# Causal attention: keys widened to 8 head slots, scores on 64x64 array tiles, and the expert weights' low halves moved to GpSimd

**Profile.** One profiled execution on the slowest core, in us unless ns is written; L12 is line 12 of the kernel. 1 busy time (PEld: TensorE's weight loads), 2 busy tenths in 40 slices (PEclk: granted clock), 3 DMA queues, 4 the chain that ended last, 5 costly groups with the idle time before them and its releaser, 6 DMA issues.

```text
span 416.1 us, 8327 instructions; the slowest of 8 cores (410.8 to 416.1 us)
## 1 busy us (share of the span) xinstructions
PE 326.7 (79%) x2701; PEld 225.0 (54%) x2735; DVE 297.8 (72%) x696; ACT 258.5 (62%) x676; POOL 203.7 (49%) x225
## 2 busy tenths in 40 slices
PE   1869989840389999805779999999999999989652
PEld 1445555730257777602446667666676776756531
DVE  3499988779549777624577776778888887775564
ACT  1346765551346666303689897897979798876332
POOL 4733775244533432045756565766667555430230
PEclk9997999755599999965899999999999999999885
DMA  6311322355212134100000000000000000000000
GB/s 179 137 49 49 97 55 88 96 133 187 27 38 53 52 53 39 33 25 8 13 0 15 2 13 2 14 1 16 2 8 13 2 8 1 2 8 3 6 6 21
DMA packets 12224, 16.16 MB, mean 39 GB/s; under 512 B 1955, under 2 KB 9254, under 8 KB 12182
## 3 DMA queue, kind: packets, MB, share of 16 engines
q1 hardware_dynamic: 9718, 12.53, 10.1%
q0 software_dynamic: 1248, 2.56, 3.8%
q10 hardware_dynamic: 1216, 0.53, 0.5%
HBM read 13.05 MB, written 2.56 MB: 38 GB/s over the span
## 4 chain that ended last, share of the span: by engine, by line
PE 47%; ACT 16%; issue 12%; DVE 12%; POOL 9%; DMA 3%; ACTq 0%; another core or an unknown queue 0%; POOLq 0%; DVEq 0%
PE bank L1284 4%; ACT probs L1100 4%; POOL perceiver_rnorm L1062 4%; PE bank L843 4%; PE bank L844 4%; PE bank L1321 4%; PE bank L845 3%; ACT perceiver_q_diag L1085 3%; PE bank L535 3%; PE bank L871 2%; PE bank L1242 2%; PE bank L1211 2%; PE bank L1222 2%; POOL attention_k_wide L432 2%; ACT perceiver_squares L1111 2%
## 5 line engine op out<-in xcount | busy, mean ns | idle before, releaser
L1062 POOL TENSOR_TENSOR perceiver_rnorm<-perceiver_square_sums,half_pow 128x8 f32<-128x8 f32 x48 | 82.9, 1736 | 42.7 <-DVE perceiver_square_sums L1205 42.3
L1205 DVE TENSOR_REDUCE perceiver_square_sums<-perceiver_squares 128x8 f32<-128x512 f32 x48 | 31.5, 681 | 32.8 <-ACT perceiver_squares L1111 29.0
L1100 ACT ACTIVATE probs<-bank,perceiver_neg_peak 128x128 f32<-128x128 f32 x128 | 45.4, 372 | 0.4
L823 POOL DMA_INDIRECT experts_rows_blk<-z_out,row_of x23 | 22.2, 964 | 38.4 <-PE bank L853 26.0
L1321 PE MATMUL bank<-perceiver_kT,perceiver_q_diag 128*128 128x128 f32 x256 | 35.4, 281 | 3.9 <-ACT probs L1100 3.3
L1184 DVE SCALAR_TENSOR_TENSOR perceiver_qk_n<-perceiver_rnorm,bank 128x512 f32<-128x512 f32 x48 | 31.8, 680 | 8.4 <-POOL perceiver_rnorm L1062 8.4
L1111 ACT ACTIVATE perceiver_squares<-bank 128x512 f32<-128x512 f32 x48 | 27.7, 617 | 14.3 <-PE bank L1212 14.3
L1211 PE MATMUL bank<-w_l,perceiver_z_h 128*128 128x512 bf16 x80 | 31.6, 395 | 4.4 <-POOL perceiver_z_l L1056 2.6
L1321 PEld LDWEIGHTS bank<-perceiver_kT,perceiver_q_diag 128*128 128x128 f32 x256 | 31.1, 191 | 7.1 <-issue 6.3
L432 POOL TENSOR_TENSOR attention_k_wide<-attention_kT,head_mask 128x2048 f32<-128x2048 f32 x8 | 28.9, 3610 | 3.8 <-ACT attention_qT L505 3.7
L1212 PE MATMUL bank<-w_h,perceiver_z_l 128*128 128x512 bf16 x77 | 30.5, 396 | 0.0
(11 more groups left out here) (250 smaller groups left out, 908.8 us busy)
## 6 DMA issues: line engine op xcount, KB each, us to landing
attention_raw<-split_w SPq DMA_DIRECT2D x16, 480.0 KB, 3.7
sorted_y<-experts_rows_blk SPq DMA_DIRECT2D x23, 64.0 KB
ternary_raw<-tern_w SPq DMA_DIRECT2D x1, 768.0 KB, 5.2
z_out<-z_rows SPq DMA_DIRECT2D x8, 64.0 KB, 2.5
perceiver_w_out<-perc_out SPq DMA_DIRECT2D x1, 512.0 KB
out<-xres SPq DMA_DIRECT2D x8, 64.0 KB, 1.5
experts_rows_blk<-z_out,row_of POOLq DMA_INDIRECT x23
ctx_rows<-ctx ACTq DMA_DIRECT2D x1, 320.0 KB, 6.3
```

The costliest lines, as they stand in the source:

```text
L1062: pool.tensor_tensor(rnorm[:, b], square_sums[:, b], c.half_pow[:, 0:8], ALU.pow).then_inc(rnorm_done, 1)
L1100: act.activation(probs[:, b, u], ps_s[:, u * P:(u + 1) * P], ACT.Exp, bias=neg_peak[:, b, u:u + 1], accum_out=sums[:, b, u:u + 1]).then_in ...
L1205: dve.reduce_sum(square_sums[:, b], squares[:, b].rearrange("p (h d) -> p h d", d=D1), AX.X).then_inc(reduced, 1)
```

**Starting point.**

- median of 3 runs: 416.84 us (415.09 to 418.25)
- profiled execution: 417.95 us, span of its slowest core 416.1 us
- spans of the eight cores: 410.8 to 416.1 us, granted TensorE clock 0.896 to 0.915
- busy shares of the span: PE 79%, DVE 72%, ACT 62%, POOL 49%
- 40 to 50 us (attention): PE 10.00, DVE 9.66, ACT 7.84, POOL 6.04 us busy, PE clock 1.00
- 60 to 70 us (attention): PE 9.19, DVE 7.75, ACT 6.84, POOL 5.50 us busy, PE clock 1.00
- 80 to 90 us (attention's last steps): PE 7.17, DVE 6.43, ACT 3.32, POOL 2.91 us busy, PE clock 0.50
- 90 to 100 us (routing): PE 0.49, DVE 8.97, ACT 3.23, POOL 7.53 us busy, PE clock 0.50

**Reference program.**

```python
def _L0_xattn_ref(q, k, v, wq, bq, wk, bk, wv, bv, wo, bo):
    qh, kh, vh = (proj(q, wq, bq), proj(k, wk, bk), proj(v, wv, bv))
    score = jnp.einsum('bhtd,bhsd->bhts', qh, kh) / jnp.sqrt(jnp.float32(n_d))
    causal = jnp.tril(jnp.ones((T, T), bool))
    score = jnp.where(causal, score, -jnp.inf)
    attn = jax.nn.softmax(score, axis=-1)
    out = jnp.einsum('bhts,bhsd->bhtd', attn, vh)
    out = out.transpose(0, 2, 1, 3).reshape(B, T, D)
    return jnp.einsum('btd,ed->bte', out, wo) + bo
...
x = x + jnp.tanh(g_xattn[0]) * _L0_xattn_ref(_layernorm(x, axis=-1), ctx_1024, ctx_1024, ...)
x = x + jnp.tanh(g_ffn[0]) * _L0_ffn_ref(_layernorm(x, axis=-1), ...)      # top-2 of 8 experts
x = x + jnp.tanh(g_xattn[1]) * _L1_xattn_ref(ctx_1024, _layernorm(x, axis=-1), ...)
x = x + jnp.tanh(g_ffn[1]) * _L1_ffn_ref(_layernorm(x, axis=-1), ...)
```

**Patch.** The mask keeps 8 slots, one pattern for partitions 0 to 63 and the same for 64 to 127, so `k_wide` is 128 x 1024: partitions 0 to 63 carry heads 0 to 7, the others heads 8 to 15. A score matmul takes 64 partitions of queries and keys, not 128, and there are still four for a tile, now one for each pair of query half and head group, on four 64x64 tiles of the array, issued after both causal fills. The low halves of all 13 expert parts are made by GpSimd, one in each of the steps 3 to 15, and ScalarE's roundings of parts 10 to 12 move into the steps too. All 16 weight loads are issued in front of the stores of the normalised rows.

```diff
--- before.py
+++ after.py
@@ -21,6 +21,7 @@
 UN = 4
 EPS = 1e-5
 H0, D0 = 16, 8
+HG = H0 // 2
 E, I = 8, 512
 H1, D1 = 16, 64
 INNER = H1 * D1
@@ -35,7 +36,6 @@
 
 W_PARTS = 16
 PART = W_ALL // W_PARTS
-EARLY_PARTS = 10
 EXPERT_PARTS = -(-W_Q // PART)
 
 
@@ -84,7 +84,7 @@
     ident = m.sb("ident", [P, P])
     ident_b = m.sb("ident_b", [P, P], BF16)
     causal = m.sb("causal", [P, S], BF16)
-    head_mask = m.sb("head_mask", [P, H0])
+    head_mask = m.sb("head_mask", [P, HG])
     half_pow = m.sb("half_pow", [P, 16])
     ones_row = m.sb("ones_row", [1, P])
     gate_cols = m.sb("gate_cols", [P, 4])
@@ -133,12 +133,15 @@
             pool.affine_select(out=c, in_=c, compare_op=ALU.is_ge, fill=FAR, base=0,
                                pattern=[[-1, S]], channel_multiplier=1).then_inc(picked, 1)
 
-        pool.wait_ge(picked, 4)
-        pool.affine_select(out=head_mask[:], in_=head_mask[:], compare_op=ALU.is_ge, fill=0.0,
-                           base=0, pattern=[[-D0, H0]], channel_multiplier=1).then_inc(picked, 1)
-        pool.wait_ge(picked, 5)
-        pool.affine_select(out=head_mask[:], in_=head_mask[:], compare_op=ALU.is_ge, fill=0.0,
-                           base=D0 - 1, pattern=[[D0, H0]], channel_multiplier=-1).then_inc(picked, 1)
+        for g in range(2):
+            half = head_mask[g * S:(g + 1) * S, :]
+            pool.wait_ge(picked, 4 + 2 * g)
+            pool.affine_select(out=half, in_=half, compare_op=ALU.is_ge, fill=0.0,
+                               base=0, pattern=[[-D0, HG]], channel_multiplier=1).then_inc(picked, 1)
+            pool.wait_ge(picked, 5 + 2 * g)
+            pool.affine_select(out=half, in_=half, compare_op=ALU.is_ge, fill=0.0,
+                               base=D0 - 1, pattern=[[D0, HG]], channel_multiplier=-1).then_inc(picked, 1)
+        pool.wait_ge(picked, MASKED)
         pool.memset(ones_row[:], 1.0).then_inc(filled, 1)
 
     def routing_constants(pool):
@@ -155,7 +158,7 @@
         pool.affine_select(out=in_front[:], in_=in_front[:], compare_op=ALU.is_gt, fill=0.0,
                            base=0, pattern=[[1, E], [-1, E]], channel_multiplier=0).then_inc(picked, 1)
 
-    ALL_FILLED, BASIC, ALL_PICKED = 9 + 2 * E, 6, 8
+    ALL_FILLED, BASIC, MASKED, ALL_PICKED = 9 + 2 * E, 6, 8, 10
 
     def load(act):
         act.dma_start(gate_cols[:], a["gates"].rearrange("(a n) -> a n", a=1).partition_broadcast(P)).then_inc(gates_in, 16)
@@ -167,7 +170,7 @@
     def basic_ready(eng):
 
         eng.wait_ge(filled, BASIC)
-        eng.wait_ge(picked, BASIC)
+        eng.wait_ge(picked, MASKED)
 
     def all_ready(eng):
 
@@ -207,7 +210,7 @@
     cT = m.sb("cT", [P, 2, 2, 2, S])
     qT = m.sb("qT", [P, UN, P])
     kT = m.sb("kT", [P, 2, P])
-    k_wide = m.sb("k_wide", [P, 2, H0, P])
+    k_wide = m.sb("k_wide", [P, 2, HG, P])
 
     v_wide = m.sb("v_wide", [P, UN, 2, H0 // 2, 2 * D0 + 2])
     peak = m.sb("peak", [P, 2, H0])
@@ -270,7 +273,7 @@
         piece(sp, xres, "x", x_in, 1)
         piece(sp, xres, "x", x_in, 2)
         sp.wait_ge(context_in[1], 16)
-        load_weights(sp, 0, EARLY_PARTS + UN)
+        load_weights(sp, 0, W_PARTS)
 
     def load_weights(sp, first, last):
         for p in range(first, last):
@@ -286,9 +289,6 @@
             sp.wait_ge(low_done, t + 1)
             sp.dma_start(z_out[t * P:(t + 1) * P], z_rows[:, t, :]).then_inc(z_stored, 16)
 
-    def late_weights(sp):
-        load_weights(sp, EARLY_PARTS + UN, W_PARTS)
-
     def high(act, p):
         act.wait_ge(raw_in[p % UN], 16 * (p // UN + 1))
         act.copy(w_h[:, p * PART:(p + 1) * PART], raw[:, p % UN, :]).then_inc(w_high_done, 1)
@@ -301,12 +301,6 @@
     def late_high(act, first, last):
         for p in range(first, last):
             high(act, p)
-
-    def routing_low(pool):
-
-        pool.wait_ge(w_low_done, EARLY_PARTS)
-        for p in range(EARLY_PARTS, EXPERT_PARTS):
-            low(pool, p)
 
     def late_low(dve, p):
 
@@ -350,8 +344,6 @@
                     dve.tensor_tensor(below[:, b, heads, :], sc,
                                       peak[:, b, heads].rearrange("p (h o) -> p h o", o=1)
                                       .broadcast_to([P, 8, S]), ALU.subtract).then_inc(below_done, 1)
-            if live(s, 3, EARLY_PARTS):
-                low(dve, s - 3)
             if live(s, 5):
 
                 t = s - 5
@@ -430,9 +422,11 @@
                 if t >= 2:
                     pool.wait_ge(scores_done, 2 * (t - 1))
                 pool.tensor_tensor(
-                    k_wide[:, b], kT[:, b:b + 1, :].broadcast_to([P, H0, P]),
-                    c.head_mask[:].rearrange("p (h o) -> p h o", o=1).broadcast_to([P, H0, P]),
+                    k_wide[:, b], kT[:, b:b + 1, :].broadcast_to([P, HG, P]),
+                    c.head_mask[:].rearrange("p (h o) -> p h o", o=1).broadcast_to([P, HG, P]),
                     ALU.mult).then_inc(k_widened, 1)
+            if live(s, 3, EXPERT_PARTS):
+                low(pool, s - 3)
             if live(s, 7):
                 t, kt = s - 7, (s - 7) % UN
                 pool.wait_ge(high_done, t + 1)
@@ -508,7 +502,7 @@
                     act.copy(v_wide[r, kt, :, :, h * D0:(h + 1) * D0],
                              ps_qkv[r, 2 * P:4 * P].rearrange("p (b c h d) -> p b c h d", b=2, c=8, h=2)
                              [:, :, :, h, :]).then_inc(v_copied, 1)
-            if live(s, 2, EARLY_PARTS):
+            if live(s, 2, EXPERT_PARTS):
                 high(act, s - 2)
 
     def tensor(pe):
@@ -531,11 +525,14 @@
                     pe.matmul(ps_s[g][:], c.ident_b[:],
                               c.causal[:].rearrange("p (o n) -> p o n", o=1).broadcast_to([P, 8, S]),
                               start=True, stop=True, skip_group_check=True)
-                    for q in range(2):
-                        mm = pe.matmul(ps_s[g][q * S:(q + 1) * S, :], qT[:, kt, q * S:(q + 1) * S],
-                                       k_wide[:, b, 8 * g:8 * g + 8, q * S:(q + 1) * S],
+                for q in range(2):
+                    for g in range(2):
+                        rows = slice(g * S, (g + 1) * S)
+                        mm = pe.matmul(ps_s[g][q * S:(q + 1) * S, :], qT[rows, kt, q * S:(q + 1) * S],
+                                       k_wide[rows, b, :, q * S:(q + 1) * S],
                                        start=False, stop=True, skip_group_check=True)
-                    mm.then_inc(scores_done, 1)
+                        if q == 1:
+                            mm.then_inc(scores_done, 1)
             if live(s, 5):
                 t, b = s - 5, (s - 5) % 2
                 pe.wait_ge(o_done, t + 1)
@@ -627,8 +624,8 @@
     stage.tensor, stage.finished, stage.qk_copied, stage.v_copied, stage.logits_copied = tensor, finished, qk_copied, v_copied, logits_copied
     stage.w_low_done, stage.low_done = w_low_done, low_done
     stage.store_rows, stage.z_stored, stage.context_rstd_done = store_rows, z_stored, context_rstd_done
-    stage.late_weights, stage.late_high, stage.late_low = late_weights, late_high, late_low
-    stage.routing_low, stage.all_weights = routing_low, all_weights
+    stage.late_high, stage.late_low = late_high, late_low
+    stage.all_weights = all_weights
     return stage
 
 
@@ -1657,7 +1654,6 @@
             attn.finished(sp)
             perc.sync(sp)
             tern.load(sp)
-            attn.late_weights(sp)
             moe.sync(sp)
             tern.store(sp)
 
@@ -1665,7 +1661,6 @@
         def _(pool):
             c.gpsimd(pool)
             attn.gpsimd(pool)
-            attn.routing_low(pool)
             moe.gpsimd(pool)
             perc.gpsimd_start(pool)
             for s in range(tern.steps):
@@ -1678,9 +1673,8 @@
             attn.loads(act)
             attn.scalar(act)
 
-            attn.late_high(act, EARLY_PARTS, EARLY_PARTS + UN)
             routed.scalar(act)
-            attn.late_high(act, EARLY_PARTS + UN, W_PARTS)
+            attn.late_high(act, EXPERT_PARTS, W_PARTS)
             moe.scalar_start(act)
             for s in range(moe.steps):
                 moe.scalar(act, s)
```

**Outcome.** New time over old: 0.9676, so faster.

The changed kernel takes 403.35 us (402.35 and 404.35), and the ratio to the kernel before is 0.9676, 95% interval 0.9629 to 0.9723. The median of all its four executions is 411.96 us; in the two others, of 419.6 and 419.7 us, some cores had a lower granted clock than the rest (0.82 to 0.85 beside 0.90 and more), so they aren't used. The profiled execution took 404.35 us, its slowest core's span is 402.6 us.

The account below looks back on a forecast made before the run. Attention was taken as bound by nearly full VectorE and TensorE, led in by GpSimd's widening, with routing a pure VectorE chain. Terms -3 - 5 + 1.5 - 4.9 = -11.4 us gave 405.4 us, range 399 to 412 us.

Parts of the forecast that it names:

- the full steps: About seven full attention steps, VectorE and TensorE binding each other: 0.7 us saved in each, 5 us in all.
- The filling: Pipeline fill at the attention's start: widening 1.8 us instead of 3.61, twice on the chain, saves about 3 us.
- The score matmuls: TensorE in the attention: about half of 19.7 us busy time goes, some 1 us a tile at full clock.
- The low halves: VectorE in the attention loses ten low halves of 1.34 us, 13.4 us in all, only partly counted as gain.
- The routing: Behind the attention: three operations of 1.99, 1.93 and 1.68 us fall to 0.23 us, saving about 4.9 us.
- The last steps: End of the attention: ScalarE's roundings that move there take back 1.5 us.
- The slower side: Attention: GpSimd's low halves hold VectorE up in ten steps, about 1.6 us each, 421 us; slower by over 1% 0.04.

**Why the prediction was right in its total, and where a step was wrong.**

The forecast was 405.4 us, a gain of 11.4 us; the kernel takes 403.35 us, about 13 us less, and all of it is won ahead of the experts, as was forecast: from the row lists to the end the cores need 307.2 us before and 307.5 us after.

**The main cause.** VectorE no longer stands still behind GpSimd's widening of the keys, which takes 1.90 us and took 3.61 us. In the kernel before, the widening started right behind the reciprocal root that VectorE's normalisation of a tile waits for, and the normalisation then stood still until the widening was over, 3.62 us for work of 0.34 us, three times in a row on seven of the eight cores. After the change it takes 0.35 us, though no line of the diff touches it. The largest saving lies there: from the first to the fourth peak search (VectorE's search for the row peaks of a tile's scores) the cores need 16.3 us and needed 22.7 us. One wait that lets the normalisation go first, with nothing removed, brought this stretch of the old kernel to 18.35 us and made that kernel 4.5 us faster (ratio 0.9892). With GpSimd writing all 16 head slots again (3.61 us) and all else as in the change, the normalisation was held again, the stretch took 20.5 us and the kernel 410.2 us, so that 7 us of the 13 were gone; that run alone doesn't tell the hold from GpSimd's fuller queue. The Trainium skill has this rule in "SBUF — State Buffer", section "Who interferes with whom": a VectorE operation such as tensor_scalar that uses both port pairs and a GpSimd operation exclude each other for the whole instruction, and the one that starts later waits. By that rule the normalisation ends with the widening, and the trace agrees: the widening ran from 25.01 to 28.62 us and the normalisation from 25.08 to 28.70 us.

**The step that failed** is the sizing of the full steps. The prediction gave them 5 us, for engines that bind each other; they gave 10.65 us (first to eighth peak search, 53.25 before by its two parts, 42.6 after). It counted the widening only as a length on the chain while the pipeline fills, and never asked why a normalisation of 0.34 us had a mean of 1.65 us, 13.2 us in all. The same hold stood in the sum for the routing's operations, and in the steps it was looked for only behind the low halves, not behind the widening.

**The filling.** Forecast 3 us for two shorter widenings at 1.8 us each; they take 1.90 us, and the first tile's peak search came 2.35 us earlier (17.5 us, 19.85 before). The size was nearly right, the cause for the most part another: with the whole widening kept and only the wait added, the first peak search came at 18.0 us. In the kernel before, the first of the held normalisations stands in front of it in VectorE's order: on one core it ran from 15.90 to 19.52 us, and the first score matmuls were over at 17.94 us.

**The score matmuls.** That about half of 19.7 us goes was right: 9.7 us remain, and four matmuls on 64x64 tiles took 1.09 us, as two on 128x64 tiles took 1.08 us before. But what this is worth depends on the rest. With the scores issued twice the changed kernel took 407.8 us, so the halving is worth 4.5 us there. It is also what shortened the stretch from the fourth to the eighth peak search, where no normalisation is held, from 30.55 to 26.3 us: with the scores issued twice that stretch went back to 29.3 us, while with 16 slots written again it stayed at 26.4 us. Put into the kernel before by itself, with 16 slots still written, it made it slower by 0.55% (0.29 to 0.81%). There the normalisations stayed held at 3.62 us, and TensorE's granted clock (median of the cores) was 0.78 and not 0.89 from the first to the fourth peak search, 0.67 and not 0.82 behind the eighth; between them the stretch was 2.3 us shorter, at 0.94 in both kernels.

**The low halves.** The prediction took 13.4 us off VectorE and counted on a part. Moved alone, with the loads and roundings, they gave 2.5 us (ratio 0.9941), less than the 3.5 us of the routing: the full steps won 4.1 us, and the last ones lost 3.1 us. Beside the narrower widening they do more than leave VectorE: with eight slots and 64x64 tiles but the low halves on VectorE, the kernel took 410.2 us, and the normalisation was held in two tiles, 1.91 us each time, since the longer step gave the widening time to be ready. Against that kernel, moving them is worth some 7 us (410.2 - 403.35): 3.5 us in the routing and 3.0 us from the first to the fourth peak search (19.3 to 16.3 us). Widening, scores and low halves overlap: their single worths inside the change, 7, 4.5 and 7 us, are more than the 13 us.

**The routing.** Forecast 4.9 us, measured 3.47 us (15.77 to 12.3 us). The mechanism was right, operations of 1.98, 1.92 and 1.67 us are back at 0.23 us. But the low half of the last part, made in the last step, runs over the routing's beginning, and another operation there takes 1.65 us. The loss is 1.4 us, as the difference of the two figures.

**The last steps** (eighth peak search to the routing). Forecast 1.5 us of loss, measured 1.75 us (16.48 to 18.23 us). The size came out by luck, since the cause was another than ScalarE's roundings, which aren't on the slowest core's chain there. The chain runs through GpSimd: two low halves of 1.97 and 1.96 us, neither of which waits for a rounding, stand before the last subtractions that the routing waits for. From the last tile's variance to the routing each core needs 5.7 us, and needed 4.3 us; every run with these low halves on GpSimd in the steps has 5.7 us, every other run 4.3 us. That is 1.4 us of the loss. The part before it was longer in two kinds of runs: with eight slots and 64x64 tiles but the low halves on VectorE, the last steps took 19.0 us at a granted clock of 0.66 (0.82 before, 0.70 after the change), and with the low halves moved alone 19.6 us, a second normalisation being held there for 1.4 to 2.2 us on every core. How much each of the two makes isn't shown.

**The slower side**, low halves that hold VectorE up in ten steps, came only at the end. In the full steps the first normalisation takes 0.35 us beside them: when it is due, GpSimd has ended the low half and waits for the next keys, 0.8 to 1.1 us in the filling steps. But the last tile's second normalisation, the one for the routing, takes 1.85 us on every core and took 0.34 us, and on three cores another takes 1.42 us.

**The total** is near in part by luck. The full steps gave 5.65 us more than their term, the filling and the routing together 2.1 us less, and the terms of the filling and of the last steps had nearly the right size from another cause.

**What to carry to other kernels.**

When a short VectorE instruction has a mean several times its shortest, look at what GpSimd does at that moment before costing anything else; a wait that reverses the order can be tried alone, and removes no work. A part's worth is not a constant: take it out of the finished change as well as putting it alone into the old kernel, since here the halved matmuls were worth 4.5 us in the one and -2.3 us in the other. Work moved to GpSimd is free only until its last pieces: here two stood in front of the next stage (1.4 us), and the third ran over that stage's first operations (1.4 us).

**What the runs showed of the hardware that was not expected.**

Halving a matmul's time can go with a lower clock and a slower kernel: with the scores alone on 64x64 tiles, and the normalisation still held, the granted clock from the first to the fourth peak search was 0.78 and had been 0.89, while the finished change, with the same tiles and no normalisation held, had 1.00 there. How much of the loss is the clock isn't shown. And the hold isn't only on tensor_scalar: beside GpSimd's operations VectorE's low halves (two operands in SBUF) took up to 1.96 us in the kernel before in place of 1.15 us, and operations of the routing 1.65 to 1.98 us in place of 0.23 us, while the peak searches, which read PSUM, kept their 0.68 us (mean of 16 before, 678 ns, eight of them beside a widening; after, 684 ns).
